# The last pair of tiles behind the loop: z12 first, residual additions on VectorE, the last addition and store in halves

## What was changed

VectorE's order behind the loop becomes: the addition of x to z1, z12, gamma and m for tile 1, the addition of x to the upper half of z0, gamma for tile 0, and the addition of m to z0 in two halves of 512 columns. GpSimd drops its two additions of x there and keeps the norms. SyncE stores each half of z0 when it is ready, so the last tile of 512 KB goes out in two transfers of 256 KB. The loop does the same as before; its addition of m to z0 only loses a parameter.

```diff
@@ -287,9 +287,10 @@
             steps(sp, step)
             sp.wait_ge(out1_ready, PAIRS)
             sp.dma_start(out_tiles[TILES - 1], z1[:, :]).then_inc(out1_stored, 16)
-            sp.wait_ge(out0_ready, PAIRS)
-            sp.dma_start(out_tiles[TILES - 2], z0[:, 1, :]).then_inc(out0_stored, 16)
-            sp.wait_ge(out0_stored, 16 * PAIRS)
+            for h, c in enumerate((lo, up_)):
+                sp.wait_ge(out0_ready, PAIRS + h)
+                sp.dma_start(out_tiles[TILES - 2][:, c], z0[:, 1, c]).then_inc(out0_stored, 16)
+            sp.wait_ge(out0_stored, 16 * (PAIRS + 1))
             sp.wait_ge(out1_stored, 16 * PAIRS)
 
         @block.gpsimd
@@ -374,10 +375,8 @@
             steps(pool, step)
             norm_z1(PAIRS - 1)
             norm_m(PAIRS - 1, 1)
-            residual1(PAIRS - 1, 3)
             norm_m(PAIRS - 1, 0)
             norm_z0(PAIRS - 1)
-            residual0(PAIRS - 1, 1, 1)
 
         @block.scalar
         def _(act):
@@ -593,11 +592,11 @@
                 nc.vector.tensor_scalar(stat(GAMMA, r), stat(NORM_Z, r), stat(HALF_OVER_M, r), 1.0, ALU.mult,
                                         ALU.min).then_inc(gamma_ready[r], 1)
 
-            def add_m0(p, par, m):
+            def add_m0(p, par):
 
                 dve.wait_ge(gamma_ready[0], p + 1)
                 dve.wait_ge(residual0_ready, 2 * p + 2)
-                nc.vector.scalar_tensor_tensor(out=z0[:, par, :], in0=m, scalar=stat(GAMMA, 0), in1=z0[:, par, :],
+                nc.vector.scalar_tensor_tensor(out=z0[:, par, :], in0=m_ps[:, :], scalar=stat(GAMMA, 0), in1=z0[:, par, :],
                                                op0=ALU.mult, op1=ALU.add).then_inc(out0_ready, 1)
 
             def add_m1(p):
@@ -706,7 +705,7 @@
                     dve.wait_ge(out1_stored, 16 * p)
                     nc.vector.tensor_tensor(z1[:, lo], a_ps[:, :], bias[:, 2, :], ALU.add).then_inc(p4_biased, 1)
                     make_gamma(p - 1, 0)
-                    add_m0(p - 1, 1 - j, m_ps[:, :])
+                    add_m0(p - 1, 1 - j)
                     split_u(p)
                     make_u2(p, j)
                     if not closing:
@@ -725,11 +724,19 @@
                         make_s2(p + 1, False)
 
             steps(dve, step)
+            dve.wait_ge(z1_squared, PAIRS)
+            nc.vector.tensor_tensor(z1[:, :], z1[:, :], x_in[:, 3, :], ALU.add).then_inc(residual1_ready, 1)
+            make_z12(PAIRS - 1, 1)
             make_gamma(PAIRS - 1, 1)
             add_m1(PAIRS - 1)
-            make_z12(PAIRS - 1, 1)
+            dve.wait_ge(z12_squared, PAIRS)
+            nc.vector.tensor_tensor(z0[:, 1, up_], z0[:, 1, up_], x_in[:, 2, up_], ALU.add).then_inc(residual0_ready, 1)
             make_gamma(PAIRS - 1, 0)
-            add_m0(PAIRS - 1, 1, m_last_ps)
+            dve.wait_ge(gamma_ready[0], PAIRS)
+            dve.wait_ge(residual0_ready, 2 * PAIRS)
+            for c in (lo, up_):
+                nc.vector.scalar_tensor_tensor(out=z0[:, 1, c], in0=m_last_ps[:, c], scalar=stat(GAMMA, 0),
+                                               in1=z0[:, 1, c], op0=ALU.mult, op1=ALU.add).then_inc(out0_ready, 1)
 
         @block.tensor
         def _(pe):
```

## What the kernel has to compute

```python
y = einsum('bct,bcd->bdt', x, cond_weights[condition])
z = einsum('bsd,od->bso', y, W) + b
u = einsum('bsd,edr->ebsr', y, A)
m = einsum('ebsr,ero,e->bso', u, B, p_scores)
norm_z = linalg.norm(z, axis=-1, keepdims=True)
norm_m = linalg.norm(m, axis=-1, keepdims=True)
gamma = minimum(0.5 * norm_z / (norm_m + 1e-6), 1.0)
out = x + z + gamma * m
```

## The kernel as it stood

| what | before |
|---|---|
| time, median of 3 runs | 952.65 us (952.53 to 954.38) |
| the profiled execution, its own time | 954.46 us |
| its span in the trace | 952.6 us |
| PE busy | 918.7 us, 96% |
| DVE busy | 583.6 us, 61% |
| ACT busy | 357.7 us, 38% |
| POOL busy | 346.1 us, 36% |
| mean granted TensorE clock | 0.983 |
| store of a tile, 512 KB, median from issue to landing | 2.7 us |

### Its profile

One profiled execution on the slowest core, in us unless ns is written; L12 is line 12 of the kernel. 1 busy time (PEld: TensorE's weight loads), 2 busy tenths in 40 slices (PEclk: granted clock), 3 DMA queues, 4 the chain that ended last, 5 costly groups with the idle time before them and its releaser, 6 DMA issues. The chain is left out here.

```text
span 952.6 us, 15191 instructions
## 1 busy us (share of the span) xinstructions
PE 918.7 (96%) x4876; PEld 789.8 (83%) x4876; DVE 583.6 (61%) x903; ACT 357.7 (38%) x704; POOL 346.1 (36%) x336
## 2 busy tenths in 40 slices
PE   6589999999999999999999999999999999999995
PEld 4478888888888888888888888888888888888883
DVE  4995566665556565556565556666555656555653
ACT  4353343434333434334334334343433343432431
POOL 2623344332244433234433234433224443323442
PEclk8699999999999999999999999999999999999998
DMA  8201222211222221122121122221122222112201
GB/s 260 78 23 69 92 92 69 91 65 48 91 91 76 84 87 47 70 91 91 69 91 45 67 91 91 69 91 67 48 88 91 81 79 90 45 69 91 92 23 66
DMA packets 32457, 75.17 MB, mean 79 GB/s; under 512 B 12729, under 2 KB 13754, under 8 KB 32442
## 3 DMA queue, kind: packets, MB, share of 16 engines
q1 hardware_dynamic: 32442, 74.99, 22.4%
HBM read 41.42 MB, written 33.55 MB: 79 GB/s over the span
## 5 line engine op out<-in xcount | busy, mean ns | idle before, releaser
L400 ACT CAST y_hi<-mix_ps 128x512 fp32r<-128x512 f32 x128 | 75.7, 591 | 322.9 <-PE mix_ps L739 322.9
L331 POOL TENSOR_TENSOR stats<-stats 128x1 f32<-128x1 f32 x32 | 17.7, 554 | 447.1 <-ACT squares L447 447.1
L575 DVE TENSOR_TENSOR s_lo<-s,s_hi 128x512 fp32r<-128x512 f32 x128 | 142.1, 1129 | 4.9 <-ACT s_hi L413 0.6
L317 POOL TENSOR_TENSOR z<-z,x_in 128x512 f32<-128x512 f32 x64 | 82.7, 1293 | 130.4 <-ACT squares L428 130.4
L739 PEld LDWEIGHTS mix_ps<-mixer,x_in 128*128 128x128 f32 x1024 | 124.0, 191 | 5.9 <-issue 1.0
L739 PE MATMUL mix_ps<-mixer,x_in 128*128 128x128 f32 x1024 | 124.6, 275 | 0.5 <-DMA mixer<-in_L_cond_weights_dram 0.5
L413 ACT CAST s_hi<-s 128x512 fp32r<-128x512 f32 x128 | 79.0, 618 | 114.3 <-POOL s L305 96.5
L554 DVE TENSOR_TENSOR y_lo<-mix_ps,y_hi 128x512 fp32r<-128x512 f32 x128 | 87.9, 687 | 53.9 <-ACT s L406 48.6
L752 PE MATMUL b_ps<-w_hi,y_hi 128*128 128x512 f32 x256 | 102.1, 399 | 7.9 <-DVE z L640 4.8
L752 PE MATMUL b_ps<-w_hi,s_hi 128*128 128x512 f32 x256 | 100.5, 392 | 9.4 <-DVE w_lo L535 9.4
L752 PE MATMUL c_ps<-w_hi,s_hi 128*128 128x512 f32 x256 | 102.4, 400 | 1.9 <-issue 1.8
(11 more groups left out here) (92 smaller groups left out, 1835.7 us busy)
## 6 DMA issues: line engine op xcount, KB each, us to landing
x_in<-in_x_dram SPq DMA_DIRECT2D x64, 512.0 KB, 3.6
out_dram<-z SPq DMA_DIRECT2D x64, 512.0 KB, 2.7
w_lo_raw<-in_L_ffn_W_dram SPq DMA_DIRECT2D x12, 256.0 KB, 7.2
mixer<-in_L_cond_weights_dram SPq DMA_DIRECT2D x128, 16.0 KB, 2.1
w_hi_raw<-in_L_ffn_W_dram SPq DMA_DIRECT2D x4, 256.0 KB, 3.7
bias<-in_L_ffn_b_dram SPq DMA_DIRECT2D x1, 512.0 KB, 5.0
a_lo_raw<-in_L_ffn_A_dram SPq DMA_DIRECT2D x1, 512.0 KB, 7.3
b_lo_raw<-in_L_ffn_B_dram SPq DMA_DIRECT2D x1, 512.0 KB, 7.9
```

Of the source, the lines that this page charges most:

```text
L317: nc.gpsimd.tensor_tensor(z0[:, par, cols], z0[:, par, cols], x_in[:, 2 * par, cols], ALU.add).then_inc(residual0_ready, 1)
L331: nc.gpsimd.tensor_tensor(stat(NORM_Z, 1), stat(Z_SQ, 1), half, ALU.pow).then_inc(norm_z_ready[1], 1)
L400: nc.scalar.copy(y_part(y_hi, r, h), mixed(h)).then_inc(y_hi_ready, 1)
L575: nc.vector.tensor_tensor(s_lo[:, n, :, :], s_raw(n), s_hi[:, n, :, :].bitcast(fp32), ALU.subtract).then_inc(s_lo_ready, 1)
```

## A guess before measuring

TensorE bounds the kernel, but the change acts on the 11.9 us serial chain behind its last matmul. Last addition 3.6 us earlier plus 0.6 us from the smaller store make 4.2: 952.65 becomes 948.4 us, range 947.6 to 949.9.

## On the chip

The edit hardly moved the run time (-0.45%).

The changed kernel takes 949.65 us (median of 6 runs, 949.04 to 950.55); the kernel before took 953.64 us in six runs (952.53 to 956.27). The ratio is 0.9955, 95% interval 0.9942 to 0.9968: 0.45% faster, and the whole interval lies beyond 0.2%.

The account below looks back on a forecast made before the run.

Parts of the forecast that it names:

- The chain of the kernel before: Behind the last matmul: 11.9 us serial, with GpSimd adding x to z1 (2.31 us) and to half of z0 (1.24).
- VectorE's addition of x to z1: Moved from GpSimd, starting about 938.8 after z1's square; twice 0.69 us, ending near 940.2, ahead of the last matmul's end.
- The queue of VectorE: VectorE's operations behind the last matmul, summed from z12 to m in two halves, end at 946.0; last addition 3.6 us earlier.
- The last store: At the kernel's end, the last transfer carries 256 KB instead of 512: 0.6 us less at roughly 420 GB/s.
- The way to the slower side: VectorE's additions stretch beside GpSimd and half stores queue behind each other and z1's store: 953.2 us; slower 0.02.
- nothing else would be later: Beside VectorE's queue: z12's square done by 942.3, GpSimd's sum and square root by 943.2, so neither delays the end.

## Review

### Why the prediction was right, and where it was off

**The main cause.** Behind the last product the kernel before ran a serial chain that crossed between engines: VectorE waited for GpSimd to add x to z1 (2.3 us), only then made z12, and z12's square on ScalarE, its sum and root on GpSimd and GpSimd's addition of x to half of z0 (1.24 us) came one behind the other. The change breaks this in two places, which overlap. With the split in all four kernels, the time from the end of the last matmul to the end of the span was 11.43 us with neither, 8.68 with z12 first alone, 9.36 with the additions of x on VectorE alone, and 8.09 with both. So the two together bring 3.34 us, and the split of the last addition and store 0.43 to 0.44 more (8.52 us without it against 8.09; 11.87 against 11.43): 3.78 us of tail in the profiled executions. The tails with neither and with both hold a stop of VectorE of 0.42 us (see below) that the one with z12 first alone lacks; against the changed kernel without the stop, 7.72 us, the additions of x left on GpSimd cost 0.96 us and not 0.59. In the timed runs the median fell from 953.64 to 949.65 us, ratio 0.9955 with an interval of 0.9942 to 0.9968.

**The chain of the kernel before** was read rightly in what it names: GpSimd's two additions and the operations between them set the end, and both additions drop off it. The prediction priced the pieces as one sum and gave no shares. Had it added up separate gains for order and move, it would have counted 1.48 us twice (2.75 + 2.07 - 3.34).

**The addition of x to z1 is free where it stands.** The prediction had VectorE's addition of x to z1 end near 940.2, ahead of the end of the last matmul; it ended at 939.89 and VectorE still waited 0.75 us. Put behind z12 instead, it added 1.12 us to the tail. It is free for its place, not for being on a fast engine.

**The queue of VectorE was mis-sized.** The prediction put 5.27 us between the end of the last matmul (940.73) and the end of the last addition (946.0); it took 5.63 us (940.61 to 946.24). The term that is missing is a stop of 0.42 us in VectorE's instruction stream, between the second and the third operation of gamma; the other terms together came out 0.06 us shorter than forecast. In the kernel before a stop of the same length stood in the chain of waits, behind GpSimd's addition of x to z1; adding up durations of rows left it out:

```profile
942.93 0.42 issue
943.35 1.28 DVE z L607
944.63 0.61 DVE z L630
```

With four idle operations put ahead in VectorE's program the stop vanished from the chain and the tail fell from 8.09 to 7.72 us, 0.37 less, about the gap of 0.36 in the sum. The Trainium skill, "Runtime: NRT & Kernel Launch", section "Instruction fetch mechanics", says that a sequencer fetches its instructions in blocks with a DMA queue of its own and that crossing from block to block is mostly hidden. The trace agrees with a fetch at such a place, a packet of the instruction queue about 1.1 us after the stop began (942.75 against 941.66); if the stop is this crossing, it was not hidden here, 0.42 us in the open. That the stop is this crossing is argued from the packet, not shown, and with the four idle operations the packet came more than 5 us earlier, at 937.4, where about 2 had been expected; why is open. That the stop goes with the place in the stream is shown: it stood at the same count of instructions before different operations, and four more ahead of it took it off the chain.

**The last store.** The prediction had 0.6 us less for half the bytes in the last transfer; from VectorE's last operation to the end of the span it was 3.04 us before and 2.46 after, 0.58 less. Of this the second operation takes 0.13 back.

**The way to the slower side did not come.** It was feared that additions on VectorE would stretch beside GpSimd and that the half stores would queue. VectorE's additions took 1.22 and 0.68 us beside GpSimd, no longer than forecast, and each half store landed in 2.0 us against 2.6 for a whole tile. It was GpSimd that was stretched: its square root of the norm of z1 took 1.59 us instead of 0.55. The prediction said that nothing else would be later, and missed this; it cost nothing, since that root ended at 940.31, the root of m1's norm behind it at 940.83, and gamma began at 941.25.

**The predicted time.** The forecast was 4.2 us off 952.65, so 948.4. The timed medians differ by 3.99 us, and of the 1.25 us between 949.65 and 948.4, 0.99 is that the kernel before itself took 953.64 us when measured again. The remaining 0.26 us is less than the spread of the runs can settle; in the tail, where the stop is seen, 4.2 was forecast and 3.78 came.

### What to carry to other kernels

At the end of a kernel, follow the chain from the last product and first start whatever feeds another engine; where two fixes shorten the same stretch, measure both, one and neither, since their gains don't add. Work that must be done on the engine of the chain costs nothing in the time in which it waits for the last product, and its whole length behind it. When a new chain is summed up from durations, carry over the "issue" pieces of the old one too, and where the part ahead of the change varies by more than the effect, compare distances from a fixed event and not spans.

### What was not expected of the hardware

An operation of VectorE that reads two tensors in SBUF held back GpSimd's small operations that began while it ran: one of 128 x 1 took 1.59 us instead of 0.55 beside an addition of 128 x 1024 (938.67 to 939.89), and with m onto z1 put before z12 again one took 0.63 instead of 0.18 beside an addition of 128 x 512. With the addition of x to z1 put behind z12, one that had begun 0.17 us before that addition (939.57 against 939.74) kept its 0.55 us, and so did one at 942.51 in the changed kernel, beside VectorE's addition of m (942.33 to 943.61), which reads one of its tensors from PSUM. The Trainium skill, "SBUF — State Buffer", section "SBUF: two separate sides", says that GpSimd and a VectorE operation with two SBUF inputs take turns on a shared pair of ports, held for a whole instruction by whichever comes first. The traces agree where VectorE came first: GpSimd's 1.59 and 0.63 us ended after VectorE's addition had. Where GpSimd had come first by 0.17 us, they don't show a wait of VectorE: its addition took 1.22 us, as it did when it came first. With m onto z1 put before z12 again, about 0.34 of the 0.45 us lay on the chain.

VectorE stopped once for up to 0.42 us with nothing to wait for. In the kernel before, the changed one, and the ones with the split taken back, with the split alone and with the addition of x to z1 behind z12, it was 0.42 us after the fifth of VectorE's operations and waits (as the trace lists them) behind the loop; with the order taken back it was 0.20 us at the same count, and with the additions of x on GpSimd that place lay in a longer wait and cost nothing. Where the fifth was a wait of 0.02 us, the next began 0.44 to 0.45 us after it had begun; where it was an operation of 0.21 us, 0.41: so the stop may run from the start of the fifth, a longer operation there hiding its part; one kernel alone shows the second case. Four operations more ahead of it removed it from the chain.
